# ScalarE takes the delta rule's state copies from VectorE, with a new order of steps

### What is the reference?

```python
def step(S, inp):
    qt, kt, vt, bt = inp
    Sk = jnp.einsum('bhk,bhkv->bhv', kt, S)
    S = S + jnp.einsum('bh,bhk,bhv->bhkv', bt, kt, vt - Sk)
    ot = jnp.einsum('bhk,bhkv->bhv', qt, S)
    return (S, ot)
S0 = jnp.zeros((Bb, H, HD, HD), x.dtype)
_, os_ = jax.lax.scan(step, S0, (qs, ks_, vs, bs))
o = jnp.moveaxis(os_, 0, 1).reshape(Bb, Ll, Dd)
...
x = x + _L0_attn_a_ref(_layernorm(x, axis=-1), ...)
x = x + _L0_ffn_ref(_layernorm(x, axis=-1), ...)
x = x + _L0_attn_b_ref(_layernorm(x, axis=-1), ...)
x = x + _L0_ffn_ref(_layernorm(x, axis=-1), ...)
x = x + _L1_attn_a_ref(_layernorm(x, axis=-1), ...)   # the delta rule
x = x + _L1_ffn_ref(_layernorm(x, axis=-1), ...)
x = x + _L1_attn_b_ref(_layernorm(x, axis=-1), ...)
x = x + _L1_ffn_ref(_layernorm(x, axis=-1), ...)
return x
```

### What was edited?

VectorE's 15 state copies per lane (60 of 128x32) and its copy of the second half of T times keys and values (4 of 128x512) become ScalarE activations with the function Copy. All five strings of `ORDER` are other ones, as the steps of ScalarE's and VectorE's programs are other ones too. ScalarE's and VectorE's arithmetic is otherwise as it was, and TensorE's instructions are the same in another order. On VectorE `q_rest` stays, now without a state copy ahead of it.

```diff
 ORDER = dict(
-    pe=("01010120202100132113232213033300300210101010021200100201202310021111310000223120223012211201211102231000"
...
+    pe=("01010120120200313223110322333003001101010100211020001201202130320201001203112103121221322102111000200121"
...
-    dve_chunk=[("s_state", CHUNKS - 1)],
+    act_chunk=[("s_state", CHUNKS - 1)],
...
-                    yield 32
-                    e.wait_ge(*after("s_tkv_rest"))
-                    e.tensor_copy(TKV[:, CHUNKS // 2:, :], t_kv[:, CHUNKS // 2:, :]).then_inc(sem("s_tkv_kept"), 1)
                     yield 34
                     e.wait_ge(*after("s_steps"))
                     e.tensor_tensor(steps_t, turn_ident[:, :].unsqueeze(1).broadcast_to([P, CHUNKS, STRIP]), step_ps, ALU.subtract)\
                         .then_inc(sem("s_steps_kept"), 1)
-                    for c in range(1, CHUNKS):
-                        yield 35 + c
-                        if c == 1:
-                            e.wait_ge(*after("s_adds"))
-                        else:
-                            e.wait_ge(*after("s_chunk", c - 1))
-                        e.tensor_copy(states[:, c, :], state_ps[:, c - 1, :]).then_inc(sem("s_state"), 1)
-                        if c == 5:
-                            yield 40.5
-                            e.wait_ge(*after("s_less"))
-                            e.tensor_tensor(q_rest, KQ[:, :, 1, :], q_less, ALU.subtract).then_inc(sem("s_q_rest"), 1)
+                    yield 40.5
+                    e.wait_ge(*after("s_less"))
+                    e.tensor_tensor(q_rest, KQ[:, :, 1, :], q_less, ALU.subtract).then_inc(sem("s_q_rest"), 1)
...
                     yield 32
                     e.wait_ge(*after("s_tkv"))
                     e.activation(TKV[:, 0:CHUNKS // 2, :], t_kv[:, 0:CHUNKS // 2, :], ACT.Copy).then_inc(sem("s_tkv_first"), 1)
+                    yield 32.5
+                    e.wait_ge(*after("s_tkv_rest"))
+                    e.activation(TKV[:, CHUNKS // 2:, :], t_kv[:, CHUNKS // 2:, :], ACT.Copy).then_inc(sem("s_tkv_kept"), 1)
+                    for c in range(1, CHUNKS):
+                        yield 35 + c
+                        if c == 1:
+                            e.wait_ge(*after("s_adds"))
+                        else:
+                            e.wait_ge(*after("s_chunk", c - 1))
+                        e.activation(states[:, c, :], state_ps[:, c - 1, :], ACT.Copy).then_inc(sem("s_state"), 1)
```

More of the change, by code:

```diff
@@ L114 @@
-    pool=("0231001122330011220303001100001112121122323222333333"),
-    sp=("00001111223223330000111122220313332300112323"))
+    pe=("01010120120200313223110322333003001101010100211020001201202130320201001203112103121221322102111000200121"
+        "32221220300021332131122211113312010322103222001132332333310102101023200203132132123333333223233003300000"
+        "30300100103003101303111011013011010120212010000010220220001002120120212020010223132310300211311103132313"
+        "23111211323132031320131110203222122013103203123021222213002301212232233300000313201223132333330231200002"
+        "21031301033321021111331033020023001322111123310101120012332221030230113033011002003330230132312212020221"
+        "00103221001100201202121112132123202302310122032211032122023211131101333322033331313231323133231303313232"
+        "22212030000031020330230202133333230012101111031312312321120322022032111302320302133323330200303100322121"
+        "33200101133030311012102201122323032222203233111000010133133231232121201113211333203123123132322223333322"
+        "3233"),
@@ new lines @@
+    act=("01001101202200013202331131213233003202001010130110101201201210232203200213210312302132112012013223121232"
+        "01012331000121230130133230212010022133030322231313233233333000000303000100010101011011020111212121212012"
+        "00123002231132302002132130120023030110203003232333123022100123123111110111303222301203322112302032220110"
+        "03203031333003103003320030132120100101202110021310211121221123232112120122012222200311313220323333332313"
+        "32313313313202231033030030321332000220100010021010231303030213101213221011111132030330212212123121223203"
+        "2320330333033321012221233032233210111331321222130233323132323"),
@@ new lines @@
+    dve=("01012010003210000010203211133111112322332233300222233310012103223102110102300120101121011001100101023222"
+        "00202221210210000201003112212113213122223023032303303303023003001000100030300301113111113111321313113132"
+        "11322222222222233222222303333330303333303303330000000000111001111000101111010000000001000200020020021212"
+        "12120222211211211111111131211131311112130233323212323333323222222223232222222322323333003333333333233130"
+        "03330033000020000111110132002111010011121002032012113322212021212033231011130000033332331331220222222210"
+        "00203111113300333233330230111321222200001300010133331310222220030003303221010121031231312032212322121211"
+        "31313131113332132022223222233133333332323"),
@@ L117 @@
+    pool=("2100031132230011220033000011001112121122322322333333"),
+    sp=("00001111222233330000111122202313332300112323"))
 PE_ONCE = """
@@ L127 @@
     f1_e1 b0_squared b1_rstd b0_rstd b_k_high b_k_middle b_max_rows b_inverse f2_squared f2_rstd
-    f2_axs f2_e1 d_squared d_rstd d_k_squared d_rk d_beta s_odd d_sigmoids s_inverse_odd s_tkv_first r_rows
+    f2_axs f2_e1 d_squared d_rstd d_k_squared d_rk d_beta s_odd d_sigmoids s_inverse_odd s_tkv_first s_tkv_kept r_rows
     r_squared r_rstd g1_n0_squared g1_n1_rstd g1_n0_rstd g1_down g1_kv_kept g1_exp g1_y g1_n2_squared
@@ L136 @@
     b_vx b_kf b_q_parts b_max_parts b_y b_x f2_xn f2_e0 f2_spread f2_axw f2_x d_beta_weights d_xn g_ones d_norm2_guarded
-    d_k_kept s_even s_cleared s_diagonal s_beta_spread s_neg s_reads s_turned s_beta_rows d_v_kept s_inverse s_kv s_inverse_rows s_inverse_scaled s_inverse_even s_tkv_kept s_steps_kept s_q_rest r_on r_x g1_xn g1_x1 g1_q_kept g1_shifted g1_shares g1_x2 g1_xm g1_e0 g1_gate g1_x h_xn h_padding h_conv h_m h_x g2_xn g2_x1 g2_q_kept
+    d_k_kept s_even s_cleared s_diagonal s_beta_spread s_neg s_reads s_turned s_beta_rows d_v_kept s_inverse s_kv s_inverse_rows s_inverse_scaled s_inverse_even s_steps_kept s_q_rest r_on r_x g1_xn g1_x1 g1_q_kept g1_shifted g1_shares g1_x2 g1_xm g1_e0 g1_gate g1_x h_xn h_padding h_conv h_m h_x g2_xn g2_x1 g2_q_kept
     g2_shifted g2_shares g2_x2 g2_xm g2_e0 g2_gate g2_x
```

### What did one profiled run look like?

One profiled execution on the slowest core, in us unless ns is written; L12 is line 12 of the kernel. 1 busy time (PEld: TensorE's weight loads), 2 busy tenths in 40 slices (PEclk: granted clock), 3 DMA queues, 4 the chain that ended last, 5 costly groups with the idle time before them and its releaser, 6 DMA issues.

```text
span 531.0 us, 15494 instructions; the slowest of 8 cores (522.9 to 531.0 us)
## 1 busy us (share of the span) xinstructions
PE 458.9 (86%) x6736; PEld 306.1 (58%) x6736; DVE 384.2 (72%) x906; ACT 315.3 (59%) x648; POOL 66.1 (12%) x60
## 2 busy tenths in 40 slices
PE   5946788977779989898979899989999998889897
PEld 3522345644434445466757677867677676758664
DVE  4992334679997765968566876577888678899972
ACT  3867999963147669573343113142579998972454
POOL 9220000012025645230000000000000000000000
PEclk9965999979879999999795887979999999999999
DMA  8574000045614000000000000000000000000001
GB/s 225 194 151 105 1 2 1 2 100 119 138 32 93 3 4 2 3 2 5 4 4 4 6 5 4 4 2 2 1 1 1 1 1 0 1 1 1 2 10 31
DMA packets 15233, 16.84 MB, mean 32 GB/s; under 512 B 1404, under 2 KB 13884, under 8 KB 14460
## 3 DMA queue, kind: packets, MB, share of 16 engines
q1 hardware_dynamic: 15164, 15.84, 12.3%
HBM read 10.10 MB, written 5.64 MB: 30 GB/s over the span
## 4 chain that ended last, share of the span: by engine, by line
PE 51%; DVE 23%; ACT 15%; DMA 4%; issue 4%; SPq 1%; POOL 0%; DVEq 0%; ACTq 0%
PE ps L920 8%; PE ps L487 5%; PE ps L1203 5%; PE ps L457 4%; PE ps L1223 4%; PE ps L1187 3%; DVE bands L1140 3%; PE ps L345 3%; PE ps L348 3%; ACT arena L503 2%; ACT L243 2%; PE ps L761 2%; DVE bands L1147 2%; DVE arena L808 2%; DMA bands<-q_out 2%
## 5 line engine op out<-in xcount | busy, mean ns | idle before, releaser
L457 PE MATMUL ps<-bands 128*128 128x256 bf16 (+1 forms) x256 | 47.4, 284 | 19.4 <-ACT arena L503 8.8
L512 ACT ACTIVATE arena<-ps,eps 128x512 f32<-128x512 f32 x64 | 41.9, 685 | 23.9 <-PE ps L457 23.7
L830 POOL TENSOR_TENSOR arena<-arena 128x512 f32<-128x512 f32 x32 | 40.9, 1297 | 63.6 <-PE ps L487 38.2
L808 DVE TENSOR_REDUCE arena<-ps 128x2 f32<-128x512 f32 x64 | 41.3, 685 | 7.9 <-PE ps L761 7.6
L457 PEld LDWEIGHTS ps<-bands 128*128 128x128 bf16 x256 | 17.6, 101 | 50.2 <-ACT arena L503 17.8
L644 DVE TENSOR_TENSOR arena<-arena,const_sb 128x1024 f32<-128x1024 f32 x16 | 19.2, 1222 | 29.7 <-ACT arena L510 29.6
L1140 DVE TENSOR_TENSOR bands<-arena,ps 128x2048 f32<-128x2048 f32 x16 | 35.9, 2282 | 1.4 <-ACT arena L1242 1.4
L1147 DVE TENSOR_TENSOR bands<-VX,arena 128x2048 f32<-128x2048 f32 x16 | 36.4, 2288 | 0.3
L348 PE MATMUL ps<-arena,const_sb 128*128 128x256 f32 x88 | 32.2, 459 | 4.8 <-ACT arena L368 3.5
L487 PE MATMUL ps<-arena,VX 128*32 128x256 f32 (+1 forms) x512 | 35.2, 374 | 0.8 <-DVE arena L644 0.8
L1203 PE MATMUL ps<-const_sb,bands 128*128 128x128 f32 x256 | 33.5, 281 | 2.2 <-DVE bands L1147 2.2
(11 more groups left out here) (278 smaller groups left out, 978.6 us busy)
## 6 DMA issues: line engine op xcount, KB each, us to landing
bands<-q_out SPq DMA_DIRECT2D x8, 384.0 KB, 5.5
w_sb<-weights_dram SPq DMA_DIRECT2D x1, 2284.0 KB, 15.2
q_out<-arena SPq DMA_DIRECT2D x8, 192.0 KB, 2.5
bands<-k_out SPq DMA_DIRECT2D x4, 384.0 KB, 6.0
q_out<-arena SPq DMA_DIRECT2D x8, 128.0 KB, 2.7
const_sb<-consts_dram SPq DMA_DIRECT2D x1, 768.0 KB, 7.9
k_out<-arena SPq DMA_DIRECT2D x4, 192.0 KB, 2.6
const_sb<-consts_dram SPq DMA_DIRECT2D x1, 592.0 KB, 7.2
```

The source lines that it names most:

```text
L457: ins = pe.matmul(ps[:, BANK, t * SEQ:(t + 1) * SEQ - lo], KX[:, hk, t * P:(t + 1) * P], QX[:, h, lo:SEQ], start=True, stop=True)
L512: act.activation(PR[:, n % RING, 0:width], scores, ACT.Exp, scale=scale, bias=ZERO)\
L808: e.tensor_reduce(neg_max[:, :, n], ps[:, BANK + n % 2, :].rearrange("p (t k) -> p t k", t=TT), AX_X, ALU.max, negate=True).then_inc(sem(" ...
L830: e.tensor_tensor(PS[:, s:s + 2, :], PR[:, n:n + 2, 0:SEQ], PR[:, n:n + 2, SEQ:2 * SEQ], ALU.add)\
```

### What were the times without the change?

| | |
|---|---|
| median of 3 runs | 535.17 us (534.59 to 539.87) |
| profiled execution, its own time | 532.81 us |
| span of its slowest core | 531.0 us (cores: 522.9 to 531.0) |
| mean granted TensorE clock of the cores | 0.925 to 0.954 |
| TensorE matmuls busy | 458.9 us, 86% of the span |
| VectorE busy | 384.2 us, 72% |
| ScalarE busy | 315.3 us, 59% |
| GpSimd busy | 66.1 us, 12% |
| chain that ended last, by engine | TensorE 51%, VectorE 23%, ScalarE 15% |

### What was expected?

Between 240 and 380 us TensorE was taken as the bound, busy 126.6 of 140 us. A third of its 13.4 us idle would go: 535.2 - 4.5 = 530.7, stated as 530.5 us, range 523 to 537.5.

### Faster or slower?

The kernel now needs 1.4% more time.

The kernel after the change takes 543.15 us (median of 4 runs, 540.99 to 543.65) against 534.88 us for the kernel before on the same chip. The ratio is 1.0145, with a 95% interval of 1.0113 to 1.0177: some 7.8 us slower. Ratios compare the faster of the two states that executions of any kernel fall into, and each "us slower" here is the ratio applied to the time of before, so it can differ a little from the difference of two medians. The profiled execution took 543.57 us, its slowest core 541.8 us.

What follows compares the result with a forecast made beforehand.

Steps and rivals of the forecast that it cites:

- VectorE loses 13.8 us of copies and 20.9 us of waiting at the head of its order: 240 to 380 us: VectorE sheds 60 state copies (11.0 us), 4 large (2.8) and 20.9 us idle ahead of them, together 34.7.
- A third of TensorE's idle time, 4.5 us, goes as other lanes' VectorE work comes sooner: 240 to 380 us: of TensorE's 13.4 us idle about a third goes, 4.5 us; the rest is waits on a lane's own chain.
- ScalarE copies a state in 198 ns, so the recurrence is no longer: A lane's recurrence: each of 15 state copies takes 198 ns instead of 187, adding 0.2 us, which is nothing.
- The stretches behind 380 us stay as they are: After 380 us: nothing changes, so the forecast takes no gain or loss there.
- The other side: ScalarE waits 20.9 us ahead of other lanes' work, TensorE's gaps fill less well; a quarter costs 5.2 us: 540.4; chance 0.14.

### Why was the prediction wrong?

It forecast 530.5 us, and the kernel takes 543.15. **The main cause of the slowdown is the new order of the steps. Moving the copies alone, in before's order, cost 0.45% and gave nothing back; the order makes the rest of the 1.45%. Its larger part lies ahead of the delta rules: with that part alone, and no copy moved, the kernel took 541.89 us against 535.71 for the kernel before, 1.13% more; with that part alone put back to before's order in the changed kernel, the loss was still 0.96%.** The parts do not add up, so the part ahead of the delta rules is worth 0.5 to 1.1%, by what it is joined to.

- *VectorE loses 13.8 us of copies and 20.9 us of waiting at the head of its order.* The first half was right: with the copies moved alone, VectorE's busy time between 240 and 380 us fell from 102.1 to 87.9 us on core 3. But neither became other work: its idle time rose from 37.9 to 52.1 us, by all that was taken off it. The waiting in front of the copies moved to the next steps that needed TensorE, of which one kind alone then waited 11.1 us. The rest became waiting for ScalarE, which ended 5.1 us of VectorE's waits before and 19.5 after the move (means over the cores).
- *A third of TensorE's idle time, 4.5 us, goes as other lanes' VectorE work comes sooner.* **This step failed: the measured effect of the move is +2.4 us, so it makes 4.5 + 2.4 = 6.9 us of the miss.** With the copies moved alone TensorE's idle time in that stretch was 16.0 us in the mean over the cores, and 14.9 before. VectorE's other work did come sooner, and the matmuls' waits for it fell from 4.1 to 2.3 us; but their waits for the copies, now in ScalarE's order, rose from 3.8 to 5.8 us. That VectorE spent about half of its idle time in that stretch (18.1 of 37.9 us) in front of one line did not show that TensorE waited much for VectorE's other work.
- *ScalarE copies a state in 198 ns, so the recurrence is no longer.* The copy was right: its median was 197 ns, against 191 on VectorE. That the move adds nothing to the recurrence was not: 60 copies of 6 ns more make 0.4 us, and the matmuls' waits for the copies grew by the 2.0 us above. The Trainium skill, in VectorE: DVE Perf Modes, section "The TRN2 errata — SBUF-src ops pay a fixed extra latency per instruction", gives 172 cycles plus the columns at 1.2 GHz for ScalarE out of PSUM. By that an estimate is (172 + 32) / 1.2 = 170 ns, which the 197 ns measured here exceed.
- *The stretches behind 380 us stay as they are, and the sum has no term for those ahead of 240 us.* **This is the second step that failed: the new order was put at nothing, without a reason, and costs 7.8 - 2.4 = 5.4 us.** All five strings differ within their first dozen digits. The last row maximum of the second attention started 6.1 us later in the mean over the cores (193.7 against 187.6 us), long ahead of the first moved copy; with the new order only up to the delta rules and no copy moved it started at 194.0.
- *The other side: ScalarE held up by the same waits and TensorE's gaps filled less well, 540.4 us.* The waiting was real: ScalarE idled 26.7 us in front of the state copies when they alone were moved, and 34.0 in the new order, against 18.1 on VectorE before (core 3). But it has a small price (+2.4 us for the move alone), and the rest of the loss is the order's, much of it in stages ahead of the delta rules, of which this rival did not speak.

The order's part from the delta rules on is a matter of its own. With the copies on VectorE it costs much: 550.7 us when only that part was new. There TensorE's weight loads and matmuls waited 14.0 + 9.6 = 23.6 us for copies on core 3, against 10.8 in before. With the copies on ScalarE that wait is 13.9 us in the new order, and the late part of the order costs between nothing (1.0145 with it, 1.0153 without, both with the new order early) and 0.5% (1.0096 against 1.0045, with before's order early). So the change's two halves do belong together: in the new order ScalarE is the better place for the copies, by 1.0281 - 1.0145 = 1.4%. The order's loss is larger than that gain.

What makes the early part slow is only partly shown. The runs show that it is the order, and the traces that the lateness arises in two places, 3.4 us by the end of the first attention and the rest by the end of the second (means over the cores). TensorE's granted clock is lower in both: the clock has two levels, 1.2 and 2.4 GHz, and its mean over the eight cores was 0.629 with the new order early and 0.754 before between 20 and 60 us, and 0.886 against 0.941 between 120 and 170 us. The Trainium skill, in TensorE: Matmul & The Clock Gate, section "What's actually happening", says that the chip sets the clock by how busy TensorE has lately been. The trace agrees between 120 and 170 us, where TensorE was busy 35.9 us instead of 39.0. Between 20 and 60 us it was busy 27.8 instead of 26.7, which does not bear the rule out. Whether the lower clock makes the stretches late or the gaps do, and which engine's string and which digits make the gaps, was not separated. Nor was it settled how the 2.4 us of the moved copies divide between TensorE's 1.1 us more of idle time and its lower clock in their stretch (0.846 against 0.885); another place for them in ScalarE's order might cost less.

### What carries over to other kernels?

Before relieving an engine that doesn't bound the stretch, look up what the bounding engine waits for, and what will wait for the engine that takes the work: here matmuls waited 4.1 us for VectorE's other work and 1.8 of them went, but 2.0 came back in front of the copies at their new place. Where a fixed order interleaves several lanes on engines that execute in order, a new order is a change of its own, which can cost more than the instructions moved with it (2.8% against 0.45% here), so price it as such and compare first and last starts of marker lines ahead of the place of the change. And measure the two halves apart and together, because they need not add up: the new order cost 15.0 us with the copies on VectorE, and 7.8 - 2.4 = 5.4 us with them on ScalarE.

### What did the runs show of the hardware?

A copy of 128x32 out of PSUM costs the two engines practically the same, 197 ns (ScalarE) and 191 ns (VectorE) in the median, and one of 128x512 costs ScalarE 598 ns and VectorE 689. In this case a small copy is thus not dearer on ScalarE, which was expected, and the large one is cheaper. What had not been expected is how much the order of the same 6736 matmuls moves TensorE's granted clock: it was 0.936 in the mean over all cores of 18 executions of the kernel before (0.919 to 0.955), 0.918 over those of 4 executions after (0.904 to 0.936), and 0.916 over those of 4 executions with the new order alone and the copies still on VectorE (0.898 to 0.927).
